# A conditional two-layer block on one core: the down product of the sample two steps back, moved from behind the fourth quarter of a step to between its second and third

## The chip, the cores and the metric

The kernel runs on one core of a Trainium2 chip. The metric is the device time of one execution in microseconds, the median of several runs. Its engines work side by side, each in the order of its own program, and wait for one another through semaphores: PE (the tensor engine: matmuls), ACT (ScalarE), DVE (VectorE), POOL (GpSimd) and SP (SyncE), the last two mostly starting DMA transfers here.

## The reference

A batch of 32 samples, each 128 rows by 512 columns in float32, goes through two layers with a residual.

```python
def layer0(x, w, W_base, b_base, As, Bs):            # 8 low-rank adapters of rank 16
    out  = einsum('btc,oc->bto', x, W_base) + b_base
    h    = einsum('btc,erc->bter', x, As)
    lora = einsum('bter,eor,be->bto', h, Bs, w)
    return out + lora * 2.0

def layer1(x, onehot, W_up, b_up, W_gate, b_gate, W_down, b_down):
    expert = argmax(onehot, axis=-1)                 # one of 8 experts for each sample
    up   = einsum('bsd,bhd->bsh', x, W_up[expert])   + b_up[expert]
    gate = einsum('bsd,bhd->bsh', x, W_gate[expert]) + b_gate[expert]
    hidden = silu(up) * gate                         # 128 x 1024
    return einsum('bsh,bdh->bsd', hidden, W_down[expert]) + b_down[expert]

x = x + layer0(x, cond, ...)
x = x + layer1(x, cond, ...)
```

## The kernel before

Every product is made of three matmuls. A float32 operand is split into a high part, rounded to the matmul's own type (ACT does that with a copy), and a low part, the rest (DVE subtracts); then high times high, high times low and low times high are added in a bank of PSUM (L990, L991, L992). All matmuls are 128 by 128 by 512 columns.

The first stage (to about 137 us) makes layer 0 for 8 groups of 4 samples and sorts the samples by expert, so that samples of one expert follow each other in runs. The second stage takes the 32 samples in that order, one in each step. In step s the sample s has four quarters on PE: up and gate of the first half of the hidden columns (quarters 0 and 1), up and gate of the second half (2 and 3). Each has 4 products, 12 matmuls. The down product of a sample, `down`, has 8 products, 24 matmuls, and works on `hid_split`, the hidden values brought back transposed through device memory, in high and low parts. It is made two steps later: step s makes `down(s - 2)`. I call it D.

The weights of one expert are 12 chunks of 128 x 1024: chunks 0 to 7 for the quarters (two for each), 8 to 11 for D. There is one set of high and one of low weights, so where the expert changes, chunks are converted in place, soon after their last use, and the step's order on ACT and DVE has fixed places for it (`switch`): chunks 0 and 1 for the next sample in the middle of a step, 2 to 4 at its end, 5 to 7 at the start of the sample's own step, 8 to 11 two steps later, ahead of its D. A word in a table tells for each sample which of these places are taken. POOL loads the raw chunks of the run after next as soon as a chunk has been converted.

The orders around the change, each engine's own:
- ACT in step s (L591): `hidden_high(s-2)` (L530, waits for the loaded hidden values and for D(s-3), which used the same buffer), `finish(s-3)` (L557, the result of D(s-3) out of PSUM), chunks 5 to 7, chunks 8 to 11, `silu` of the first half (L551), chunks 0 and 1 of the next, two seeds of PSUM banks with the bias (L514) and the high part of the next x (L509), `silu` of the second half, a seed, chunks 2 to 4 of the next, and `seed_gate`, the last seed, which waits for DVE's gated product of the second half.
- DVE in step s (L929): chunks 5 to 7, `seed_down(s-2)` (L847: residual plus bias into D's bank), `hidden_low(s-2)` (L873), chunks 8 to 11 (all conversions are at L765), `gated` of the first half (L859), its transposition (L866), chunks 0 and 1 of the next, the low part of the next x, `gated` of the second half, its transposition, chunks 2 to 4 of the next.
- SP in step s (L318): the result of s-3 out, the hidden values of s-1 in (L303, behind `hidden_low(s-2)`, one buffer), x of s+2 in, the residual of s-1 in (L282), the hidden values of s out.
- PE in step s (L1087): the four quarters, then D(s-2). D waits for `d_seeded` (seed_down), `hid_lo_ready` (hidden_low) and, chunk by chunk, `down_ready`. The quarters wait for `q_seeded`, `x1_lo_ready`, `early_ready` and `mid_ready`.

PE's loop holds two steps, an even and an odd one. Behind the last step the D of the last two samples follow.

Of the kernel before, what the change touches and what calls it, by code (L numbers as in the profile page):

```python
# [27 lines left out]
B, S, D = 32, 128, 512  # L28
# [40 lines left out]
def program(nc, x_t, cond_row, cond_t, l0_w, l0_b, l1_w, l1_b, out):  # L69
# [6 lines left out]
    with ExitStack() as ctx:  # L76
# [910 lines left out]
        def _(pe):  # L987
            def product(dst, still_hi, still_lo, moving_hi, moving_lo, first, last, onto=False):

                nc.tensor.matmul(dst, still_hi, moving_hi, start=first and not onto, stop=False, skip_group_check=onto)  # L990
                nc.tensor.matmul(dst, still_hi, moving_lo, start=False, stop=False, skip_group_check=onto)  # L991
                return nc.tensor.matmul(dst, still_lo, moving_hi, start=False, stop=last, skip_group_check=onto)  # L992
# [58 lines left out]
            def weights_low(s, c):  # L1051

                ready, size, index = group_of(c, early_ready, mid_ready, down_ready)
                pe.wait_ge(ready, s * size + (index + 1))

            def quarter(s, n, q):

                if q == 0:

                    pe.wait_ge(x1_lo_ready, s + 1)  # L1060

                pe.wait_ge(q_seeded, s * 4 + (q + 1))
                for c in range(2 * q, 2 * q + 2):
                    weights_low(s, c)
                    for k in range(2 * (c % 2), 2 * (c % 2) + 2):
                        f = slice(k * P, (k + 1) * P)
                        fl = slice(D + k * P, D + (k + 1) * P)
                        w = slice((4 * q + k) * N, (4 * q + k + 1) * N)
                        got = product(q_ps[q][:, :], x1_split[n][:, f], x1_split[n][:, fl], w_hi[:, w], w_lo[:, w],
                                      k == 0, k == KD - 1, onto=True)  # L1070
                    got.then_inc(ug_used, 1)

            def down(s, n, hi=hid_hi, lo=hid_lo, last=False):

                pe.wait_ge(d_seeded, s + 1)
                pe.wait_ge(hid_lo_ready, s + 1)
                for c in range(DN):
                    if last and c == DN // 2:
                        pe.wait_ge(hid_lo_ready, s + 2)
                    weights_low(s, UG + c)  # L1080
                    for k in range(2 * c, 2 * c + 2):
                        f = slice(k * P, (k + 1) * P)
                        w = slice((2 * UG + k) * N, (2 * UG + k + 1) * N)
                        got = product(d_ps[n][:, :], hi[:, f], lo[:, f], w_hi[:, w], w_lo[:, w], k == 0, k == KH - 1, onto=True)
                    got.then_inc(down_used, 1)

            def step(s, n):  # L1087

                for q in range(4):
                    quarter(s, n, q)  # L1090
                down(s - 2, n)

            for s in range(2):
                for q in range(4):
                    quarter(s, s, q)
            with pe.Fori(1, B // 2) as i:
                step(i * 2, 0)
                step(i * 2 + 1, 1)
            down(B - 2, 0, tail_hi[0], tail_lo[0])
            down(B - 1, 1, tail_hi[1], tail_lo[1], last=True)  # L1100

# [39 lines left out]
```

## Time and profile before

| | |
|---|---|
| median of 3 runs | 664.59 us (664.27 to 665.94) |
| the profiled execution | 664.68 us, its span 663.0 us |
| PE busy | 657.1 us of the span, 99%, 2888 matmuls |
| DVE busy | 366.3 us, 55% |
| ACT busy | 299.7 us, 45% |
| DMA | 146.49 MB, 221 GB/s over the span |

The span is the time from the first to the last instruction of the one execution that the profiler recorded. Times in rows are microseconds from the span's start unless marked ns. In a row of the order of time, "x3" means three such instructions merged, and the bracket says how long the engine had been idle before and for what. Matmuls overlap: a matmul's own length, 0.39 us, is more than the distance to the next one's start, and it is the distance that counts. The chain of work that ended last runs on PE for 98% of the span.

### The profile page before, as it was taken

How to read it: one execution, taken by the hardware profiler on the slowest of the kernel's cores; microseconds unless marked ns; L12 is line 12 of the kernel's file. 1: busy time of each engine (PE TensorE's matmuls, PEld its weight loads, DVE VectorE, ACT ScalarE, POOL GpSimd, SP SyncE). 2: the span in 40 equal slices, each digit the busy share in tenths (PEclk: the TensorE clock that was granted, in tenths of full speed). 3: DMA queues.
4: the chain of work that ended last, by engine and by line, in shares of the span. 5: the costliest groups of instructions: out<-in, count | busy, mean ns of one | idle time of the engine just before them, and what ended most of it. 6: DMA issues, size and time to landing. Idle time of an engine off the chain costs nothing.

```text
span 663.0 us, 11227 instructions
## 1 busy us (share of the span) xinstructions
PE 657.1 (99%) x2888; PEld 541.3 (82%) x2888; DVE 366.3 (55%) x505; ACT 299.7 (45%) x434; POOL 54.3 (8%) x109
## 2 busy tenths in 40 slices
PE   8999999999999999999999999999999999999997
PEld 5888888888888888888888888888888888888886
DVE  4878887652257364736334636334748494635634
ACT  5222333322366354636334635335557574536533
POOL 0000000003002100200000300000303030100000
PEclk9999999999999999999999999999999999999999
DMA  8487988738968955786335885335889899743332
GB/s 284 126 253 247 306 268 267 214 122 256 335 219 273 304 179 177 259 287 190 111 111 174 277 278 172 111 111 191 288 274 369 293 355 327 250 154 117 105 119 86
DMA packets 79907, 146.49 MB, mean 221 GB/s; under 512 B 7185, under 2 KB 44818, under 8 KB 77970
## 3 DMA queue, kind: packets, MB, share of 16 engines
q1 hardware_dynamic: 60528, 82.73, 39.3%
q0 software_dynamic: 13888, 54.53, 24.6%
q10 hardware_dynamic: 5474, 9.06, 3.9%
q14 instruction: 14, 0.11, 0.1%
q8 instruction: 3, 0.05, 0.0%
HBM read 104.35 MB, written 41.94 MB: 221 GB/s over the span
## 4 chain that ended last, share of the span: by engine, by line
PE 98%; DMA 1%; SPq 0%; ACT 0%; DVE 0%; issue 0%
PE bank L990 33%; PE bank L992 33%; PE bank L991 33%; DMA l_raw<-l_w 1%; SPq L232 0%; DVE l_lo L765 0%; ACT l_hi L451 0%; SPq L229 0%; ACT row L557 0%
## 5 line engine op out<-in xcount | busy, mean ns | idle before, releaser
L514 ACT ACTIVATE bank<-bias 128x512 f32 (+1 forms) x128 | 76.6, 600 | 99.3 <-DVE hidden L859 74.9
L990 PE MATMUL bank<-w_hi,x_split_even 128*128 128x512 f32 x256 | 99.6, 389 | 0.0
L991 PE MATMUL bank<-w_lo,x_split_even 128*128 128x512 f32 x256 | 99.6, 389 | 0.0
L992 PE MATMUL bank<-w_hi,x_split_even 128*128 128x512 f32 x256 | 99.6, 389 | 0.0
L990 PE MATMUL bank<-w_hi,x_split_odd 128*128 128x512 f32 x256 | 99.6, 389 | 0.0
L991 PE MATMUL bank<-w_lo,x_split_odd 128*128 128x512 f32 x256 | 99.6, 389 | 0.0
L992 PE MATMUL bank<-w_hi,x_split_odd 128*128 128x512 f32 x256 | 99.6, 389 | 0.0
L990 PE MATMUL bank<-w_hi,hid_split 128*128 128x512 f32 x240 | 93.4, 389 | 0.0
L991 PE MATMUL bank<-w_lo,hid_split 128*128 128x512 f32 x240 | 93.4, 389 | 0.0
L992 PE MATMUL bank<-w_hi,hid_split 128*128 128x512 f32 x240 | 93.4, 389 | 0.0
L530 ACT ACTIVATE hid_split<-late 128x1024 fp32r<-128x1024 f32 x30 | 31.9, 1062 | 131.7 <-PE bank L992 77.3
L859 DVE TENSOR_TENSOR hidden<-bank,early 128x512 f32<-128x512 f32 x64 | 44.1, 688 | 78.4 <-PE bank L992 78.4
L847 DVE TENSOR_TENSOR bank<-row,bias 128x512 f32<-128x512 f32 x32 | 22.4, 699 | 98.1 <-DMA row<-nat_scratch 66.7
L765 DVE TENSOR_TENSOR w_lo<-raw,w_hi 128x1024 fp32r<-128x1024 f32 x54 | 63.2, 1209 | 17.8 <-ACT w_hi L569 17.4
L990 PE MATMUL bank<-x_hi,l_hi 128*128 128x512 f32 x159 | 62.0, 390 | 1.0 <-DVE l_lo L765 1.0
L991 PE MATMUL bank<-x_lo,l_hi 128*128 128x512 f32 x159 | 61.9, 389 | 0.0
L992 PE MATMUL bank<-x_hi,l_lo 128*128 128x512 f32 x159 | 61.9, 389 | 0.0
L873 DVE TENSOR_TENSOR hid_split<-late,hid_split 128x1024 fp32r<-128x1024 f32 x30 | 36.7, 1222 | 37.8 <-ACT hid_split L530 37.8
L991 PEld LDWEIGHTS bank<-w_lo,x_split_even 128*128 128x128 f32 x256 | 48.0, 188 | 10.0
L991 PEld LDWEIGHTS bank<-w_lo,x_split_odd 128*128 128x128 f32 x256 | 48.0, 188 | 10.0
L990 PEld LDWEIGHTS bank<-w_hi,x_split_even 128*128 128x128 f32 x256 | 48.0, 188 | 10.0
L992 PEld LDWEIGHTS bank<-w_hi,x_split_odd 128*128 128x128 f32 x256 | 48.0, 188 | 10.0
(118 smaller groups left out, 879.2 us busy)
## 6 DMA issues: line engine op xcount, KB each, us to landing
raw<-l_w POOLq DMA_DIRECT2D x42, 512.0 KB, 5.7
raw_late<-l_w POOLq DMA_DIRECT2D x42, 512.0 KB, 8.8
late<-hid_scratch SPq DMA_DIRECT2D x124, 128.0 KB, 2.9
nat_scratch<-turned SPq DMA_DIRECT2D x32, 256.0 KB, 4.8
bias<-l_b POOLq DMA_DIRECT2D x8, 1024.0 KB, 6.9
hid_scratch<-late SPq DMA_DIRECT2D x16, 512.0 KB, 3.6
row<-nat_scratch SPq DMA_DIRECT2D x32, 256.0 KB, 3.1
out<-row SPq DMA_DIRECT2D x32, 256.0 KB, 2.1
```

Of the source, the lines that this page charges most:

```text
L514: nc.scalar.activation(q_ps[q][:, :], bias[:, bass.ds((run % 2) * BIAS + q * N, N)], ACT.Copy).then_inc(q_seeded, 1)
L530: nc.scalar.activation(hid_hi[:, :].rearrange("p (k i a) -> p i k a", k=KH, i=NQ), hid_t[:, :].rearrange("p (i k a) -> p i k a", k=KH, i=N ...
L765: return nc.vector.tensor_tensor(lo, whole, hi.bitcast(F32), ALU.subtract)
L847: nc.vector.tensor_tensor(d_ps[n][:, :].rearrange("t (k i a) -> t k i a", k=KD, i=NQ), resid[:, :].rearrange("t (i k a) -> t k i a", k=KD, ...
L859: nc.vector.tensor_tensor(hidden[:, :], q_ps[2 * half + 1][:, :], act_up[:, :], ALU.mult).then_inc(h_ready, 1)
L873: nc.vector.tensor_tensor(hid_lo[:, :].rearrange(by_quad, k=KH, i=NQ), hid_t[:, :].rearrange("p (i k a) -> p i k a", k=KH, i=NQ), hid_hi[: ...
L990: nc.tensor.matmul(dst, still_hi, moving_hi, start=first and not onto, stop=False, skip_group_check=onto)
L991: nc.tensor.matmul(dst, still_hi, moving_lo, start=False, stop=False, skip_group_check=onto)
L992: return nc.tensor.matmul(dst, still_lo, moving_hi, start=False, stop=last, skip_group_check=onto)
```

## The change

On PE, `down(s - 2, n)` stands between quarters 1 and 2 of the step instead of behind quarter 3. The loop ends one pair of steps earlier; step 30 is written out in the new order, step 31 in the old one, since its D of sample 29 keeps its place behind the fourth quarter. The orders of all other engines are the same.

```diff
             def step(s, n):
 
-                for q in range(4):
-                    quarter(s, n, q)
+                quarter(s, n, 0)
+                quarter(s, n, 1)
                 down(s - 2, n)
+                quarter(s, n, 2)
+                quarter(s, n, 3)
 
             for s in range(2):
                 for q in range(4):
                     quarter(s, s, q)
-            with pe.Fori(1, B // 2) as i:
+            with pe.Fori(1, B // 2 - 1) as i:
                 step(i * 2, 0)
                 step(i * 2 + 1, 1)
+            step(B - 2, 0)
+            for q in range(4):
+                quarter(B - 1, 1, q)
+            down(B - 3, 1)
             down(B - 2, 0, tail_hi[0], tail_lo[0])
             down(B - 1, 1, tail_hi[1], tail_lo[1], last=True)
```

PE's program before, at the end of the second quarter of an even step in the loop (bank6 is the second quarter's, bank7 the third's, bank4 the down product's; the bracket names the semaphores waited for):

```order
L991 MATMUL bank6<-w_lo_50,x1_split_even0_78 128x512
L992 MATMUL bank6<-w_hi_49,x1_split_even0_78 128x512
L1062 REGISTER_ALU
L1054 REGISTER_ALU [waits q_seeded]
L990 MATMUL bank7<-w_hi_49,x1_split_even0_78 128x512 [waits early_ready]
L991 MATMUL bank7<-w_lo_50,x1_split_even0_78 128x512
```

The same place now:

```order
L991 MATMUL bank6<-w_lo_50,x1_split_even0_78 128x512
L992 MATMUL bank6<-w_hi_49,x1_split_even0_78 128x512
L1075 REGISTER_ALU
L1054 ISA [waits hid_lo_ready,d_seeded]
L990 MATMUL bank4<-w_hi_49,hid_split0_90 128x512 [waits down_ready]
L991 MATMUL bank4<-w_lo_50,hid_split0_90 128x512
```

Here 24 matmuls of the down product and their three kinds of waits have come in ahead of the third quarter. PE's program before, at the end of the fourth quarter of that step (bank0):

```order
L991 MATMUL bank0<-w_lo_50,x1_split_even0_78 128x512
L992 MATMUL bank0<-w_hi_49,x1_split_even0_78 128x512
L1075 REGISTER_ALU
L1054 ISA [waits hid_lo_ready,d_seeded]
L990 MATMUL bank4<-w_hi_49,hid_split0_90 128x512 [waits down_ready]
```

And now, where the next step's first quarter (bank5) follows at once:

```order
L991 MATMUL bank0<-w_lo_50,x1_split_even0_78 128x512
L992 MATMUL bank0<-w_hi_49,x1_split_even0_78 128x512
L1060 REGISTER_ALU
L1062 ISA [waits x1_lo_ready]
L1054 ISA [waits q_seeded]
L990 MATMUL bank5<-w_hi_49,x1_split_odd0_88 128x512 [waits early_ready]
```

The 24 matmuls between the fourth quarter and the next step's first quarter are gone from there.

## Rows read from the trace of the kernel before

**Rows 1.** The page: busy time, share of the span and instructions of each engine

```profile
PE 657.1 (99%) x2888; PEld 541.3 (82%) x2888; DVE 366.3 (55%) x505; ACT 299.7 (45%) x434; POOL 54.3 (8%) x109
```

**Rows 2.** PE's waits: line waited for, us in total, times, longest

```profile
PE bank L1046 <- POOL warm L370: 1.5, 1, 1.5
PE bank L990 <- DVE l_lo L765: 1.0, 1, 1.0
PE bank L1006 <- ACT x_hi L447: 0.2, 1, 0.2
```

**Rows 3.** Order of time, first ten us: start, length, what, idle before

```profile
1.52 3.23 PE L1046 MATMUL bank<-warm 128*128 128x512 bf16 x8 [1.52 <-POOL warm L370]
...
8.79 0.83 DVE L765 TENSOR_TENSOR l_lo<-l_raw,l_hi 128x640 fp32r<-128x640 f32 x1 [0.65 <-ACT l_hi L451]
...
9.76 0.47 PE L990 MATMUL bank<-x_hi,l_hi 128*128 128x512 f32 x1 [0.95 <-DVE l_lo L765]
...
10.07 0.40 PE L991 MATMUL bank<-x_lo,l_hi 128*128 128x512 f32 x1
...
10.30 0.40 PE L992 MATMUL bank<-x_hi,l_lo 128*128 128x512 f32 x1
```

**Rows 4.** Order of time, PE: first matmuls of steps 5 and 6

```profile
207.79 0.39 PE L990 MATMUL bank<-w_hi,x_split_odd 128*128 128x512 f32 x1
...
224.11 0.39 PE L990 MATMUL bank<-w_hi,x_split_even 128*128 128x512 f32 x1
```

**Rows 5.** Order of time, ACT: end of step 11, start of step 12

```profile
317.76 0.60 ACT L514 ACTIVATE bank<-bias 128x512 f32 x1 [2.13 <-DVE hidden L859]
322.23 1.06 ACT L530 ACTIVATE hid_split<-late 128x1024 fp32r<-128x1024 f32 x1 [3.86 <-PE bank L992]
```

**Rows 6.** Order of time, DVE: end of step 11, start of step 12

```profile
316.95 0.69 DVE L859 TENSOR_TENSOR hidden<-bank,early 128x512 f32<-128x512 f32 x1 [0.98 <-PE bank L992]
...
319.99 0.70 DVE L847 TENSOR_TENSOR bank<-row,bias 128x512 f32<-128x512 f32 x1 [1.61 <-issue]
323.32 1.23 DVE L873 TENSOR_TENSOR hid_split<-late,hid_split 128x1024 fp32r<-128x1024 f32 x1 [2.63 <-ACT hid_split L530]
```

**Rows 7.** Order of time, DVE: end of step 4, start of step 5 (expert changes)

```profile
202.71 0.69 DVE L859 TENSOR_TENSOR hidden<-bank,early 128x512 f32<-128x512 f32 x1 [1.13 <-PE bank L992]
...
204.07 3.46 DVE L765 TENSOR_TENSOR w_lo<-raw,w_hi 128x1024 fp32r<-128x1024 f32 x3
210.51 1.23 DVE L765 TENSOR_TENSOR w_lo<-raw,w_hi 128x1024 fp32r<-128x1024 f32 x1 [2.99 <-ACT w_hi L569]
...
213.93 0.69 DVE L847 TENSOR_TENSOR bank<-row,bias 128x512 f32<-128x512 f32 x1
214.53 1.22 DVE L873 TENSOR_TENSOR hid_split<-late,hid_split 128x1024 fp32r<-128x1024 f32 x1
```

**Rows 8.** Order of time, ACT: the same stretch

```profile
201.09 2.94 ACT L569 ACTIVATE w_hi<-raw 128x1024 fp32r<-128x1024 f32 x3
...
207.99 1.06 ACT L530 ACTIVATE hid_split<-late 128x1024 fp32r<-128x1024 f32 x1 [3.47 <-PE bank L992]
...
209.43 1.05 ACT L569 ACTIVATE w_hi<-raw 128x1024 fp32r<-128x1024 f32 x1
```

**Rows 9.** Order of time, DVE: step 23, where down chunks are converted as well

```profile
508.29 1.22 DVE L873 TENSOR_TENSOR hid_split<-late,hid_split 128x1024 fp32r<-128x1024 f32 x1
509.42 4.62 DVE L765 TENSOR_TENSOR w_lo<-raw_late,w_hi 128x1024 fp32r<-128x1024 f32 x4
```

**Rows 10.** Order of time, ACT and DVE: step 2, the first down product's inputs

```profile
166.81 1.06 ACT L530 ACTIVATE hid_split<-late 128x1024 fp32r<-128x1024 f32 x1 [6.36 <-DMA late<-hid_scratch]
...
167.90 1.23 DVE L873 TENSOR_TENSOR hid_split<-late,hid_split 128x1024 fp32r<-128x1024 f32 x1 [5.98 <-ACT hid_split L530]
```

**Rows 11.** Order of time, DVE: hidden_low in steps 6 and 24

```profile
231.09 1.22 DVE L873 TENSOR_TENSOR hid_split<-late,hid_split 128x1024 fp32r<-128x1024 f32 x1
...
526.47 1.22 DVE L873 TENSOR_TENSOR hid_split<-late,hid_split 128x1024 fp32r<-128x1024 f32 x1
```

## The prediction, made before the changed kernel ran

> **What bounds the kernel now.** I read the busy shares first, then what the tensor engine (PE) waited for, then its matmuls in order of time, and last ScalarE (ACT) and VectorE (DVE) around single steps. PE is busy for 99% of the span, DVE for 55% and ACT for 45% [rows 1]. All its waits are three, 2.7 us together, and they lie in the first ten microseconds [rows 2]. So behind the start the kernel lasts as long as PE's matmuls, 0.227 us from one start to the next; there is no wait that a new order could remove. What is left to ask is whether PE still finds its inputs ready.
>
> I call the instant at which PE begins step s "A". Step 5 begins at 207.79 and step 6 at 224.11 [rows 4], 16.32 us for 72 matmuls; a quarter is 12 matmuls or 2.72 us, the down product D is 24 or 5.44 us. As PE never waits, all steps from 2 on are 16.32 us apart: three back from step 5 lies step 2 at 158.83, eighteen on lies step 23 at 501.55.
>
> **What the change moves.** Nothing is added or removed: 72 matmuls in each step before and after, and the tail is the same, so with all inputs in time the kernel would take the same 664.7 us. ACT, DVE, the DMA queues of SP and POOL keep their own orders. Moved are two distances on PE. D(s-2) began 10.88 us after A and now begins 5.44 us after it. And the fourth quarter of step s-1, which ended 5.44 us before A, now ends at A itself. Measured from the end of that quarter, D had 16.32 us of cover and has 5.44. That instant is the right origin, because DVE's gated product of the second half (L859) waits for this quarter, and everything that D needs stands behind it in DVE's and ACT's fixed order: the transposition, the conversions of a new expert's weights, seed_down, hidden_low, and on ACT seed_gate, then hidden_high. What was early and is freed: hidden_high(s-2) also waited for D(s-3), which is now over 5.44 us before A.
>
> **An ordinary step.** The fourth quarter of step 4 ended at 207.79 less 5.44, or 202.35, and the gated product that waits for it starts at 202.71, 0.36 us later [rows 4, 7]. ACT's seed starts 0.81 us behind the gated product and takes 0.60 [rows 5, 6]: A+1.77. From the start of hidden_high to the start of hidden_low are 1.09 us, and hidden_low takes 1.23 [rows 5, 6]: A+4.09. From the end of a DVE operation to the matmul that waited for it I take 0.14 us, from 9.62 to 9.76 at the start [rows 3]. Input ready at A+4.2 against 5.44: no wait. In even steps, at the loop's turn, DVE's seed_down starts 3.04 us after the gated product, behind a gap of 1.61 [rows 6], and ends at A+4.1; hidden_low then ends at A+5.2 to 5.3 and D is ready at A+5.4. That is no margin at all, and the register work between ACT's seed and hidden_high is hidden today under a wait for PE, so the trace does not price it: between 0 and DVE's own gap in that place, about 1.6 us. The first gives no wait, the second 0.4 us in each of 13 even steps, 5.2 us. The row nearest to it, the end of DVE's seed_down, puts D right at its due time, so I take little, 1.0 us in all.
>
> **A step in which the expert changes.** This is the cost. Three chunks of weights are converted after the gated product and three more before seed_down. In step 5 the rows are: gated at 202.71, three conversions ending at 207.53, three more with seed_down 3.42 us behind the first of them, hidden_low 0.60 us behind seed_down and 1.22 long [rows 7]. Before, DVE stood idle 2.99 us between the two groups, because chunk 5 waited for D and hidden_high on ACT; it won't now. ACT's chunks 2 to 4 start 1.46 us behind the third quarter (202.35 less 2.72 is 199.63, the row says 201.09) and take 2.94; the third quarter now ends at A-2.72, so they end at A+1.7. Behind them stand the seed, 0.6, and hidden_high; chunk 5 starts 1.44 us after hidden_high and takes 1.05 [rows 8]. That makes it ready at about A+4.7, before DVE is done with chunk 4 at A+5.2. So DVE runs through: 4.82 + 3.42 + 0.60 + 1.22 = 10.06 us, with 0.36 and 0.14 at the ends A+10.56 against 5.44. PE waits 5.1 us. The three-and-three pattern occurs seven times (DVE has seven such groups, of which [rows 7] show one), in steps 5, 9, 15, 21, 23, 25 and 30. In steps 23 and 25 a down chunk of the previous expert is due as well: D starts only behind its first conversion, 1.13 + 1.15 us after hidden_low begins [rows 9], so the wait is 6.2 us; the other three come every 1.15 us and D uses one each 1.36 us. Five waits of 5.1 and two of 6.2 are 37.9 us. A wait stops PE with the step's last two quarters and every later step behind it, and as PE has no idle time to give back, each is paid in full.
>
> **The start.** Hidden_high(0) waits 6.36 us for a load and runs at 166.81; hidden_low(0) ends at 169.13 [rows 10]. Neither depends on the moved product. D(0) had to start at 158.83 + 10.88 = 169.71, 0.4 us later; now it is due at 164.27 and can start at 169.27: 5.0 us.
>
> **Smaller terms.** In steps 7, 11, 17 and 27 only down chunks are converted. ACT: A+1.77, the first chunk 1.44 us after hidden_high begins, DVE 1.08 after that (209.43 to 210.51), 1.15 long, 0.14 to PE [rows 7 to 9]: A+5.58, 0.14 late, and before hidden_high the same unpriced register work, here without the loop's turn: I take 0.25 for it, half of DVE's gap as its upper end. That is 0.4 each, 1.6 us, ends 0 and 3.8. Loads: in the step behind a change the hidden rows and the residual landed late even before, behind 12 chunks of 512 KB. Step 6's hidden_low ended at 232.31 [rows 11], 24.5 us after step 5 began; with step 5 longer by 5.1 it is due 26.9 us after. SP's loads go out when hidden_low(3) is done, 2.4 us later than before, so it ends at 27 if the whole delay passes through, and at 24.5 if the queue is bound by bytes. In steps 24 and 26 the same sum gives up to 1.2 us each (527.69 less 501.55 is 26.1, plus up to 2.9 as the down chunks stand ahead too, against 27.96) [rows 11]. I take 1.0 us for all six, ends 0 and 3.6.
>
> **The clock after a wait.** The trace has no wait of 5 us on PE after the start. At the start, after idleness, eight bf16 matmuls of 512 columns took 3.23 us, 0.40 each, and those of the stages behind take 0.23, with 0.95 us of waiting in between [rows 2, 3]. 512 columns in 0.40 us are the lower level, 1.2 GHz, those in 0.23 the upper, 2.4. If a long wait brings the lower level back for as many matmuls, it costs 8 times 0.17 or 1.4 us; over eight waits 11.2 us, and nothing if it never does. 5 us lies between the two cases the trace has and near neither, so I take half, 5.6 us.
> The Trainium skill, "TensorE: Matmul & The Clock Gate", section "HAM oscillation — how this bites in real kernels", says that a wait for inputs between bursts of matmuls can drop the array to half rate, so that the next burst starts slow, each time anew. By it the sum would lie towards the 11.2 us, without it at 0; the rows above can't decide it. It speaks against this change, which turns a PE that never waits into one that waits eight times.
>
> **The sum.** 37.9 + 5.0 + 1.0 + 1.6 + 1.0 + 5.6 = 52.1 us on the profiled execution's 664.68 us (span 663.0 and 1.7 around it), which is 0.1 above the median of the runs, 664.59. That gives 716.8, rounded 717 us.
>
> **The rivals.**
> No clock loss: the same waits, but PE resumes at full rate. For it: the short waits at the start did so. 664.68 + 46.5 = 711 us.
> Full clock loss and late loads: every long wait is followed by slow matmuls, and the step behind each change waits again for its hidden rows. For it: hidden_high already waited 6.36 us for such a load at the start [rows 10]. Against: PE's own waits give the loads time. 42.9 + 1.0 + 1.6 + 3.6 + 11.2 = 60.3 us, 725 us; with the other terms at their ends too, 5.2 and 3.8, it is 731 us.
> Shorter waits: DVE's or ACT's work overlaps better than I add up, for instance the conversions of chunks 2 to 4 or the seed are partly done when the quarter ends. Against: their order is fixed behind the gated product. Two us less in each of eight waits and no clock loss give 695 us.
> Not slower: the moved product finds its inputs within 5.44 us everywhere. It is one mechanism: D(s-3) ends 5.44 us earlier, hidden_high waited for it, 3.86 us in the ordinary step [rows 5], and if the whole chain on ACT and DVE moved forward by that, nothing would be late and the time stays 664.7 us. It decides at 5.44 us from the quarter's end to hidden_low's end. For it: in ordinary steps that is what happens. Against: in a changing step 10.06 us of DVE's work lie behind the gated product, which can't move forward.
>
> **Chances.** Forecast (some waits cost clock) 45%, no clock loss 25%, full loss and late loads 20%, shorter waits 7%, not slower 3%. The range 706 to 730 us leaves out the last two and some of the third. No change is anything within 0.3%, which is what a measurement of this kernel can tell; only the last case reaches it, and 1% is left for a gain: faster 1%, same 2%, slower 97%.
>
> **What the profile after would show.** PE's waits should show about eight of 4.5 to 6.5 us, in front of L990 with hid_split and released by DVE's L873 (two by a w_lo conversion, L765), about 43 us in all; ordinary steps should still take 16.3 us, changing ones about 21.5. DVE should have no idle time between chunk 4 and chunk 5. Right behind each wait the matmuls show 0.4 or 0.23 us from start to start, which settles the clock term. The forecast is wrong in its core if PE's waits add up to less than 35 us, or if they come in steps without a change of expert.

## The result, and the profile after

| | before | after |
|---|---|---|
| median (runs) | 664.58 us (4) | 728.93 us (4: 727.1 to 729.95) |
| ratio | | 1.095, 95% interval 1.092 to 1.098 |
| the profiled execution's own time, and its span | 664.68, 663.0 us | 729.95, 728.3 us |

The change made the kernel 9.5% slower: 64 us. The forecast was 717 us, in a range of 706 to 730. The page's first part, busy time and share of the span, answers to [rows 1]:

```profile
PE 681.0 (94%) x2888; PEld 550.6 (76%) x2888; DVE 365.4 (50%) x505; ACT 297.8 (41%) x434; POOL 54.0 (7%) x109
```

The same 2888 matmuls are busy for 24 us more, and 41 us more of the span are idle on PE. DVE and ACT do the same work as before. PE's waits, which answer to [rows 2] (line waited for: us in total, times, longest):

```profile
PE bank L990 <- DVE hid_split L873: 29.0, 9, 5.5
PE bank L990 <- DVE w_lo L765: 11.3, 3, 5.5
PE bank L1046 <- POOL warm L370: 1.5, 1, 1.5
PE bank L990 <- DVE l_lo L765: 1.3, 1, 1.3
```

The two lines at the top are new: PE waits for the low part of the hidden values and for weight conversions. DVE in step 5, in order of time, answers to [rows 7]:

```profile
217.13 0.69 DVE L859 TENSOR_TENSOR hidden<-bank,early 128x512 f32<-128x512 f32 x1 [6.57 <-PE bank L992]
217.86 0.71 DVE L866 STREAM_TRANSPOSE late<-hidden 128x512 f32<-128x512 f32 x1
218.49 4.59 DVE L765 TENSOR_TENSOR w_lo<-raw,w_hi 128x1024 fp32r<-128x1024 f32 x4
223.00 2.36 DVE L765 TENSOR_TENSOR w_lo<-raw_late,w_hi 128x1024 fp32r<-128x1024 f32 x2
225.27 0.69 DVE L847 TENSOR_TENSOR bank<-row,bias 128x512 f32<-128x512 f32 x1
225.87 1.22 DVE L873 TENSOR_TENSOR hid_split<-late,hid_split 128x1024 fp32r<-128x1024 f32 x1
```

The 2.99 us of idle time between the two groups of conversions are gone, all six follow each other, and hidden_low ends at 227.09. Step 5 began at 216.78; the down product D, due 5.44 us later, begins at 227.33. PE's order of time there, the start of D:

```profile
227.33 0.79 PE L990 MATMUL bank<-w_hi,hid_split 128*128 128x512 f32 x1 [4.58 <-DVE hid_split L873]
227.92 0.63 PE L991 MATMUL bank<-w_lo,hid_split 128*128 128x512 f32 x1
228.34 0.63 PE L992 MATMUL bank<-w_hi,hid_split 128*128 128x512 f32 x1
228.77 0.63 PE L990 MATMUL bank<-w_hi,hid_split 128*128 128x512 f32 x1
```

Behind the first of them, which is 0.59 us ahead of the second, they come 0.43 us apart, and 0.23 us apart again from the tenth on. The bracket, 4.58 us, is less than the 5.11 us that D is late by. Of the difference 0.16 us is that a matmul's recorded end lies behind the next one's due start, and 0.37 us are lost earlier, in the second quarter:

```profile
219.27 0.39 PE L992 MATMUL bank<-w_hi,x_split_odd 128*128 128x512 f32 x1
219.73 0.50 PE L990 MATMUL bank<-w_hi,x_split_odd 128*128 128x512 f32 x1
220.07 0.40 PE L991 MATMUL bank<-w_lo,x_split_odd 128*128 128x512 f32 x1
```

That quarter also lost its cover: the fourth quarter now ends right ahead of the step, so DVE has only just converted the second quarter's first chunk (218.49 and some 1.2 us for one). It costs nothing here, as D would wait for it anyway.

The windows of the stretch from D's start on (length, busy time of PE, PEld, DVE, ACT, POOL, then the granted clock, DMA share and GB/s) show the clock:

```profile
227.30:230.90 3.60, 3.57 (x9) 2.87 (x10) 1.79 (x3) 0.60 (x1) 2.05 (x4) 0.53 1.00 365
230.90:234.50 3.60, 3.60 (x18) 2.97 (x17) 0.00 (x0) 0.00 (x0) 0.00 (x0) 1.00 1.01 339
```

A granted clock of 0.53 is about the lower of the two levels, 1.2 GHz, and 1.00 the upper. Read this way from PE's order of time, each step gives a late start of D (beyond the 5.44 us that two quarters take) and a length of D over 5.44 us:

| step | 2 | 5 | 9 | 15 | 21 | 23 | 25 | 30 | sum |
|---|---|---|---|---|---|---|---|---|---|
| D late by, us | 5.70 | 5.11 | 5.11 | 5.12 | 5.11 | 6.06 | 6.06 | 5.07 | 43.3 |
| D too long by, us | 2.74 | 1.71 | 2.48 | 2.25 | 2.10 | 1.96 | 1.82 | 1.62 | 16.7 |

The other steps lose 2.65 us by D's late start, 0.03 to 0.40 us each in 14 of them, and 2.1 us as D itself takes 0.08 to 0.18 longer there. The first stage was 0.55 us longer in this execution. 43.3 + 16.7 + 4.7 + 0.55 is 65.3 us, the difference of the spans.

### The profile page after: what moved, and what is told of

Read it like the earlier page. It is cut to its first block, busy times and chain, and to the rows that moved or that the text cites. A ratio compares the mean times of both kernels' runs of the same rounds, so it can differ in the third digit from the quotient of the medians.

```text
span 728.3 us, 11198 instructions
## 1 busy us (share of the span) xinstructions
PE 681.0 (94%) x2888; PEld 550.6 (76%) x2888; DVE 365.4 (50%) x505; ACT 297.8 (41%) x434; POOL 54.0 (7%) x109
## 4 chain that ended last, share of the span: by engine, by line
PE 82%; DVE 8%; issue 4%; DMA 3%; DVEq 2%; ACT 0%; SPq 0%
PE bank L990 28%; PE bank L991 27%; PE bank L992 27%; DVE w_lo L765 4%; DVE hid_split L873 2%; DMA late<-hid_scratch 1%; DVE hidden L859 1%; DMA hid_scratch<-late 1%; DVE bank L847 1%; DMA l_raw<-l_w 1%; DVEq L778 0%; DVEq L912 0%; DVEq L917 0%; DVEq L847 0%; DVE late L866 0%
## 5 line engine op out<-in xcount | busy, mean ns | idle before, releaser
L990 PE MATMUL bank<-w_hi,hid_split 128*128 128x512 f32 x240 | 103.2, 430 | 40.4 <-DVE hid_split L873 29.0
L551 ACT ACTIVATE early<-bank 128x512 f32<-128x512 f32 x64 | 37.9, 591 | 208.4 <-PE bank L992 208.4
L991 PE MATMUL bank<-w_lo,hid_split 128*128 128x512 f32 x240 | 99.5, 415 | 0.0
L992 PE MATMUL bank<-w_hi,hid_split 128*128 128x512 f32 x240 | 98.9, 412 | 0.0
L990 PEld LDWEIGHTS bank<-w_hi,hid_split 128*128 128x128 f32 x240 | 49.1, 205 | 59.3 <-issue 35.5
L990 PEld LDWEIGHTS bank<-w_hi,x_split_odd 128*128 128x128 f32 x256 | 48.0, 188 | 12.7 <-DVE w_lo L765 3.0
L992 PEld LDWEIGHTS bank<-w_hi,hid_split 128*128 128x128 f32 x240 | 48.7, 203 | 11.2
L991 PEld LDWEIGHTS bank<-w_lo,hid_split 128*128 128x128 f32 x240 | 49.2, 205 | 9.9
L992 PEld LDWEIGHTS bank<-w_hi,x_split_odd 128*128 128x128 f32 x256 | 48.1, 188 | 10.1
```

The lines of the kernel that those rows point to most:

```text
L551: nc.scalar.activation(act_up[:, :], q_ps[2 * half][:, :], ACT.Silu).then_inc(silu_ready, 1)
```

## The experiments

The theory after the result is that PE loses what D's inputs are late by, because the distance from the fourth quarter's end to D fell from 16.32 to 5.44 us, and each long wait also lowers PE's clock for the first matmuls behind it. The rivals: the matmuls behind a wait are slow by what DMA, DVE and ACT do just then; the loads and not DVE's order set the waits; the earlier D costs or gains something of its own. All edits are against the changed kernel unless said otherwise, and every ratio is against runs of the kernel before on the same chip, whose medians were 664.67 to 665.16 us.

**The clock: the wait filled with work.**

```diff
+                for _ in range(FILL.get(s, 0)):
+                    nc.tensor.matmul(bank[2][:, :], x1_split[n][:, 0:P], x1_split[n][:, 0:N], start=True, stop=True)
                 down(s - 2, n)
...
-            with pe.Fori(1, B // 2 - 1) as i:
-                step(i * 2, 0)
-                step(i * 2 + 1, 1)
-            step(B - 2, 0)
+            for s in range(2, B - 1):
+                step(s, s % 2)
```

The first of four such kernels has FILL = {2:25, 5:22, 9:22, 15:22, 21:22, 23:26, 25:26, 30:22}.

> PE's steps 2 to 30 are written out instead of looped, and in the eight steps with a long wait (2, 5, 9, 15, 21, 23, 25, 30) PE makes 22 to 26 extra matmuls of its own ahead of the down product, about as long as the wait; their result goes to an unused bank. Idle-clock theory: the down product starts when it did, but all its matmuls come every 0.227 us, so the 16.7 us of slow matmuls vanish: 728.9 - 16.7 = 712 us. Rival, that the matmuls behind a wait are slow because of what DMA, DVE and ACT do at that time: slow ones stay, 729 us.

Measured: 716.07 us (715.28 to 717.03), ratio 1.077 (1.075 to 1.078). Step 5 in PE's order of time:

```profile
219.52 5.15 PE L1094 MATMUL bank<-x_split_odd 128*128 128x512 f32 x22
224.51 0.39 PE L990 MATMUL bank<-w_hi,hid_split 128*128 128x512 f32 x1
224.73 0.39 PE L991 MATMUL bank<-w_lo,hid_split 128*128 128x512 f32 x1
```

D is as late as before, but runs at 0.23 us from the first matmul on, though DMA, DVE and ACT do the same beside it. No down product of this kernel has a slow matmul; that rival falls. The time is 4 us above the 712 expected: the 22 extra ones take 4.99 us, a little more than the wait, so D starts 0.3 us later in the changing steps, and the loads of the steps behind, with less time to land, are waited for longer (step 6 by 0.94 us, where it was 0.34).

The control has no extra matmul, only the steps written out:

> The same written-out steps without any extra matmul, to tell what writing out does by itself. Both theories: the changed kernel's time, 729 us, with eight waits of 5.1 to 6.1 us. If fetching the longer program cost something, it would show here as short waits of PE without a releaser.

727.62 us (two runs, ratio 1.094): writing out changes little, and the short waits got no longer. D is late by 4.98 us instead of 5.11 in steps 5, 9, 15 and 21, and all eight Ds are slow again, 18.3 us too long together.

**How long a wait does it.** Doses that leave a part of the wait idle:

> Written out, with extra matmuls that leave a part of each wait idle: steps 2, 5, 9, 15, 21, 23, 25, 30 have 16, 18, 12, 8, 4, 10, 14, 6 of them, so about 2.1, 1.0, 2.4, 3.3, 4.2, 3.8, 2.9, 3.7 us stay idle. Idle-clock theory: the down products start as before; those behind a short rest of idleness run at full rate, those behind a long one at 0.43 us a matmul, between 712 and 729 us in all. If only the presence of a wait mattered and not its length, all eight stay slow: 729 us.

719.98 us (two runs). Step 9, then step 15, at the start of D:

```profile
295.11 0.47 PE L990 MATMUL bank<-w_hi,hid_split 128*128 128x512 f32 x1 [1.64 <-issue]
295.42 0.40 PE L991 MATMUL bank<-w_lo,hid_split 128*128 128x512 f32 x1
...
399.79 0.50 PE L990 MATMUL bank<-w_hi,hid_split 128*128 128x512 f32 x1 [2.55 <-DVE hid_split L873]
400.10 0.62 PE L991 MATMUL bank<-w_lo,hid_split 128*128 128x512 f32 x1
400.52 0.63 PE L992 MATMUL bank<-w_hi,hid_split 128*128 128x512 f32 x1
```

Idle for 1.64 us, D is fast; idle for 2.55, eight matmuls come 0.43 us apart. Steps 2, 5 and 9 were fast, the other five slow. The doses swapped:

> The doses of extra matmuls swapped between the steps, to tell the length of the idle rest from its place: steps 2, 5, 9, 15, 21, 23, 25, 30 have 4, 8, 4, 12, 18, 20, 18, 14. Steps 15 and 21, slow with 8 and 4 extra ones, now rest idle for about 2.2 and 0.9 us, steps 5 and 9, fast with 18 and 12, for about 3.1 and 4.1. If the length decides, the down products of 2, 5 and 9 are slow and those of 15, 21, 23, 25 and 30 are fast: about 715 to 720 us. If the place decides, 5 and 9 stay fast and 15 and 21 slow.

717.85 us (two runs). Step 5 with 8 extra ones, then step 15 with 12:

```profile
225.19 0.67 PE L990 MATMUL bank<-w_hi,hid_split 128*128 128x512 f32 x1 [2.55 <-DVE hid_split L873]
225.66 0.63 PE L991 MATMUL bank<-w_lo,hid_split 128*128 128x512 f32 x1
...
404.30 0.47 PE L990 MATMUL bank<-w_hi,hid_split 128*128 128x512 f32 x1 [1.65 <-issue]
404.60 0.40 PE L991 MATMUL bank<-w_lo,hid_split 128*128 128x512 f32 x1
```

Steps 2, 5 and 9 are slow now, the others fast: the length decides, not the place. Only around 2 us do equal waits end differently, as the next experiment shows.

**D one quarter later.**

```diff
                 quarter(s, n, 1)
-                down(s - 2, n)
                 quarter(s, n, 2)
+                down(s - 2, n)
                 quarter(s, n, 3)
```

> The down product between the third and the fourth quarter, 2.72 us later than in the changed kernel. If the waits are only the distance between the fourth quarter's end and DVE's end, each shrinks by 2.72 us: 4 x 2.39, 2 x 3.34, 2.35 and 2.98, together 21.6 us, and the short waits of ordinary steps vanish. Without loss of clock behind waits that short: 664.6 + 21.6 + 0.6 = 687 us; with the 2.1 us each that the long ones cost: 704 us. Rival, that loads and not DVE's order set the waits: they don't shrink alike.

695.21 us (693.83 to 698.91), ratio 1.047 (1.043 to 1.051). The late starts were 2.38, 2.40, 2.39 and 2.40 us in steps 5, 9, 15 and 21, 3.34 twice, 2.36 in step 30 and 2.56 in step 2. The seven of the changing steps shrank by 2.71 to 2.73, so they are a distance and nothing else. Step 2's shrank by 3.14, as it hangs on a load whose landing moves from kernel to kernel. The short waits of ordinary steps went, but for 0.7 us in step 6 and 0.25 in step 22. The clock lay between my two cases. Of the four waits of the same length two were followed by slow matmuls and two not, here steps 5 and 9:

```profile
222.22 0.49 PE L990 MATMUL bank<-w_hi,hid_split 128*128 128x512 f32 x1 [1.86 <-DVE hid_split L873]
222.55 0.39 PE L991 MATMUL bank<-w_lo,hid_split 128*128 128x512 f32 x1
...
290.87 0.49 PE L990 MATMUL bank<-w_hi,hid_split 128*128 128x512 f32 x1 [1.86 <-DVE hid_split L873]
291.20 0.40 PE L991 MATMUL bank<-w_lo,hid_split 128*128 128x512 f32 x1
...
292.17 0.63 PE L992 MATMUL bank<-w_hi,hid_split 128*128 128x512 f32 x1
```

In step 9 the first five matmuls still come at about the full rate, and the fall follows behind them.

**D one quarter earlier** (`down(s - 2, n)` behind `quarter(s, n, 0)`).

> The down product between the first and the second quarter, 2.72 us earlier than in the changed kernel. Eight waits grow by 2.72 us each to 65 us together, and every ordinary step waits too: 1.5 us in the four plain odd ones, 2.9 in 17 others, together 55 us. With 2.1 us of slow matmuls behind each of the eight long waits: 664.6 + 65 + 55 + 17 = 802 us; if waits of 2.9 us cost clock as well, up to 35 us more.

831.3 us (two runs, ratio 1.25). The eight late starts grew to between 7.70 and 8.79 us, by 2.72 each but in step 2, where it is 2.0. Ordinary odd steps wait 1.4 to 2.0 us, the others mostly 2.5 to 3.1. Those of up to 1.6 us cost no clock, most of the longer ones did, so the time is above the 802 us of the first case.

**Step 2 in the old order.**

```diff
-            with pe.Fori(1, B // 2 - 1) as i:
+            for q in range(4):
+                quarter(2, 0, q)
+            down(0, 0)
+            step(3, 1)
+            with pe.Fori(2, B // 2 - 1) as i:
```

> Only step 2 keeps the old order, with the first down product behind the fourth quarter. Theory: this takes away the first wait (5.70 us) and its slow matmuls (2.74 us) and nothing else: 728.9 - 8.4 = 720.5 us. Rival, that a later step takes the loss over because the loads of the following samples are late: 724 to 729 us, with a new wait in step 3 or 4.

727.46 us (725.4 to 728.5), ratio 1.094, so the gain of 8.4 us did not come: it is 1.5 us between the medians, 4.6 between the two profiled executions. This one went the rival's way. D(0) starts at 169.74 without a wait, and the next D waits 2.85 us for an input that is late itself. DVE's seed_down needs the residual, and hidden_low stands behind it:

```profile
181.54 0.70 DVE L847 TENSOR_TENSOR bank<-row,bias 128x512 f32<-128x512 f32 x1 [9.02 <-DMA row<-nat_scratch]
...
183.47 0.47 PE L990 MATMUL bank<-w_hi,hid_split 128*128 128x512 f32 x1 [2.69 <-DVE hid_split L873]
```

In the changed kernel the same seed_down starts at 186.11 without a wait for the load, and D(1) at 189.58 on time: the pause in step 2 had covered it. Of the rest, part lies in the clock: in this execution the waits of steps 5 to 30, as long as ever, cost 15.4 us against 13.9 in the table above.

**DVE's order.**

```diff
-                if start != 0:
-                    switch(word, mid=range(EARLY, UG))
                 if start is None or start >= 2:
...
                     hidden_low(s - 2)
+                if start != 0:
+                    switch(word, mid=range(EARLY, UG))
```

> The changed kernel, but DVE makes seed_down and hidden_low ahead of the conversions of chunks 5 to 7 instead of behind them. DVE-order theory: in steps 5, 9, 15, 21 and 30 the down product is ready 3.4 us earlier, so those waits shrink from 5.1 to 1.7 us and their slow matmuls (10.2 us together) go; steps 23 and 25 stay at 6.1 us as a down chunk's conversion still comes last; the first wait stays: 728.9 - 17 - 10.2 = 702 us. Rival, that ACT or a load is next in line right behind: waits of 4 us or more stay, about 725 us.

701.48 us (699.37 to 703.9), ratio 1.057 (1.054 to 1.059). D is late by 1.8 us in steps 5, 9, 15, 21 and 30, with full rate behind the wait; steps 23 and 25 kept 6.07 and 6.06. DVE in step 5:

```profile
217.20 3.45 DVE L765 TENSOR_TENSOR w_lo<-raw,w_hi 128x1024 fp32r<-128x1024 f32 x3
220.57 0.69 DVE L847 TENSOR_TENSOR bank<-row,bias 128x512 f32<-128x512 f32 x1
221.17 1.22 DVE L873 TENSOR_TENSOR hid_split<-late,hid_split 128x1024 fp32r<-128x1024 f32 x1
```

The short waits of even steps vanished too, so they were made by DVE's register work on the switch ahead of seed_down, not by ACT's ahead of hidden_high.

**DVE's and ACT's order.** In steps with a switch DVE takes chunks 2 and 3, seed_down, hidden_low, then 8 to 11, 4, and 5 to 7; ACT takes 8 to 11 before 5 to 7. From DVE's part of the edit:

```diff
+                if start is None or start >= 3:
+                    switch(word, down=range(UG, CHUNKS))
+                if start != 0:
+                    switch(word, fourth=(4,), mid=range(EARLY, UG))
...
-                    switch(word, ends=range(2, EARLY))
+                    switch(word, ends=range(2, 4))
```

> As the last one, and also: DVE converts the down chunks, then chunk 4, then 5 to 7, all behind hidden_low, and ACT converts the down chunks ahead of 5 to 7. Theory: the waits in the seven changing steps shrink to 0.6 us, to 1.7 in steps 23 and 25, all without loss of clock; the first wait with its slow matmuls (8.4 us) and the short waits (4.7) stay: 664.6 + 3 + 3.4 + 8.4 + 4.7 + 0.6 = 685 us. If it comes to that, the whole loss was the distance in DVE's and ACT's orders, and what is left can't be below the kernel before. Rival: chunks 4 to 7 are late for the third and fourth quarter instead, over 690 us.

684.74 us (682.17 to 686.71), ratio 1.029 (1.026 to 1.032). In the five steps D is late by 0.46 to 0.58 us, and 0.37 to 0.46 of that is lost in the second quarter, not in front of D. But step 23 was late by 2.88 and step 25 by 4.42 us, with 2.83 more behind it, since there a load is next in line, as ACT's order of time shows:

```profile
553.80 1.06 ACT L530 ACTIVATE hid_split<-late 128x1024 fp32r<-128x1024 f32 x1 [3.37 <-DMA late<-hid_scratch]
```

The agreement with 685 us is partly chance: this loss and the short waits that went, which I had left in the sum, cancel.

**The third place with these orders: two misses.** Both kernels take the last one's orders with D in the third place, the second with steps 2 and 3 in the old order of PE.

> The down product between the third and the fourth quarter, with DVE's and ACT's new orders together. In the seven changing steps the inputs are ready 6.0 us (8.3 where a down chunk is due) after the fourth quarter's end, and the cover is 8.16 us: no wait, or one of 0.2. The first wait of 2.6 to 3 us with 1.7 us of slow matmuls stays: 664.7 + 4.5 to 5 = 669.5 us. Rival, that late loads take over in steps 3 and 22 to 27, as they did once in step 25: up to 676 us.

> As the last one, with steps 2 and 3 in the old order. If the whole loss is cover that is too short, nothing of it is left and the time is that of the kernel before, 664.7 us within 0.3%; if late loads wait behind, it stays 2 us or more above, and if the earlier down product gained anything by itself, it would show as less than 663 us.

709.50 us (ratio 1.068) and 707.22 us (1.064), worse than without the new orders. D itself was never late by more than 0.2 us. The waits had gone to the third quarter, which starts 5.44 us after the step when D no longer stands before it, and finds chunk 4 converted only behind hidden_low (behind the down chunks as well in steps 23 and 25, where it waits 5.5 us and more). In step 5 of the first:

```profile
220.23 0.50 PE L993 MATMUL bank<-w_hi,x_split_odd 128*128 128x512 f32 x1 [0.97 <-DVE w_lo L765]
```

In all, PE waited 28.7 us for conversions and for the signals that stand among them in DVE's program; 4.1 of that is step 2's, behind its late load. I had moved the conversions for one order of PE and kept them for another.

**The third place, fitted.** D is third again, with steps 2 and 3 in PE's old order. From step 4 on DVE takes chunks 2 to 5, seed_down, hidden_low, chunks 8 to 11, 6 and 7, and ACT the same chunks in the same order. DVE's part:

```diff
+                if start is None:
+                    switch(word, mid=(5,))
                 if start is None or start >= 2:
...
+                if start is None:
+                    switch(word, mid=(6, 7))
                 gated(s, 0, start == 0)
```

> The last two placed the conversions for the wrong quarter: with the down product third, the third quarter starts 5.44 us after the fourth of the step before, and chunk 4 was only ready after hidden_low. Here from step 4 on DVE and ACT take chunks 2, 3, 4, 5, then seed_down and hidden_low (ACT: hidden_high), then the down chunks, then 6 and 7; steps 2 and 3 keep the old order. If only the distance from each input's end to its matmul counts: D is ready 8.3 us after the fourth quarter against 8.16, 0.2 us in five steps, 9.5 against 8.16, 1.3 us in steps 23 and 25; chunks 6 and 7 are ready at 10.6 (15.2 in steps 23 and 25) against 13.6 and 15.0: 0.2 to 1 us more in two steps. 664.7 + 1 + 2.6 + 1 = 669 us, without slow matmuls. Rival, that the earlier down product costs something else too: over 672 us.

673.33 us (672.65 to 674.77), ratio 1.013 (1.011 to 1.015). PE's waits:

```profile
PE bank L998 <- DVE w_lo L769: 3.7, 4, 1.2
PE bank L1054 <- POOL warm L370: 1.5, 1, 1.5
PE bank L998 <- DVE x_split_even L769: 0.9, 2, 0.5
PE bank L998 <- DVE l_lo L769: 0.8, 1, 0.8
```

No matmul is slow. The loss by steps is 0.4 us in each of five changing steps, all of it in the second quarter, and 3.0 and 4.0 us in steps 23 and 25, where seven conversions meet: 9 us, the difference of the spans (671.7 against 663.0). I had expected 4.6; in these two steps the third quarter's chunks and the next step's x are late as well. The loss is again all in PE's waits for named inputs. An earlier D gains nothing by itself in any of these kernels, as PE had no idle time to win back, and none of the twelve beats the kernel before.

## Why the prediction was right or wrong

**The bound and what moves**: held. All extra time is PE's, in front of the moved product or in its slow first matmuls, and DVE's and ACT's work stayed the same.

**The changing steps**: forecast five waits of 5.1 and two of 6.2 us, 37.9 in all; the trace has 5.11, 5.11, 5.12, 5.11, 5.07, 6.06 and 6.06, or 37.6. The instant was right too: D ready 10.56 us after the step's start was the forecast, and step 5 shows 227.33 less 216.78. What the forecast left out is that the second quarter's chunks lost cover as well; its 0.37 us are part of D's 5.11. The order experiments show the cause, as putting hidden_low ahead of three conversions took 3.3 us off each wait and moving D by a quarter 2.72.

**The start**: 5.0 us forecast, 5.70 measured. The load of the hidden values landed later (hidden_high at 167.96 against 166.81 in [rows 10]; 0.55 us of this is the longer first stage). Nothing ahead of this load differs between the kernel before, the changed one and the one with step 2 in the old order, and yet hidden_high came 7.98, 8.58 and 7.67 us after the start of step 2: this input is good to about 1 us only. The forecast also did not see that taking this wait away gains little: it was partly cover for the next loads, and without it D was late by 2.85 us in step 3.

**Short waits**: forecast 1.0 + 1.6 + 1.0, measured 4.7 us, 2.1 of it not as waits but as D running 0.1 to 0.18 us too long behind them. ACT's register work, which I could not price, is nothing: in step 6, with an even number, hidden_high follows the seed at once:

```profile
241.10 0.60 ACT L514 ACTIVATE bank<-bias 128x512 f32 x1 [2.38 <-DVE hidden L859]
241.67 1.06 ACT L530 ACTIVATE hid_split<-late 128x1024 fp32r<-128x1024 f32 x1
```

**The clock after a wait**: this is the term that was mis-sized, and it is nearly the whole difference of 12 us. The step that failed is "so I take half, 5.6 us": measured are 16.7 us, three times as much, and above the upper end of 11.2 as well. Both factors were low. The clock fell after eight waits of eight and not after half; and a fall cost 1.62 to 2.74 us instead of 1.4, because I took the number of slow matmuls from the start (eight, all there were of that kind) and their spacing as the mean of a merged row, 0.40 us, where the rows behind the waits show 0.43. Here 7 to 13 were slow. The 5 us "between the two cases the trace has and near neither" should have stayed a range, not a midpoint. The Trainium skill, "TensorE: Matmul & The Clock Gate", section "HAM oscillation — how this bites in real kernels", says that each long enough wait for inputs makes the next burst of matmuls start slow anew. The trace agrees: eight long waits, eight slow starts.

**The rivals**: "full clock loss and late loads" named the right size by its clock part (725 us against 728.9); its other half, late loads behind each change, did not come in the changed kernel, but did where the pauses were shortened. "No clock loss" is the filled kernel, forecast 711 and measured 716. "Shorter waits" did not happen: no changing step was late by less than 5.07 us. "Not slower" failed where it was said it would, at the 10 us of DVE's work.

## What to carry to other kernels

Before a product is moved ahead on an engine that never waits, ask from which event its inputs' work really starts, and measure the new distance against that chain at the worst step, not at the ordinary one: here 4 us of work in most steps, but 10 where the weights change. An order of one engine is fitted to those of the others; two of these kernels got worse because conversions were placed for a different order of PE. And price a wait on the matmul engine at more than its length: those of 5 us cost 2 us more each in slow matmuls. A wait that is removed may also have hidden a load that then makes the next one: removing 8.4 us in step 2 won 1.5 us by the medians.

## What the runs showed of the hardware

The outcome of a pause for the clock is more regular than I had thought. The profiles of the changed kernel and of the twelve experiments have 115 waits of over 0.8 us on PE in the second stage (the bracket's idle time). Of those of 0.8 to 1.82 us, 31, none was followed by matmuls at the lower level. Of those of 1.83 to 2.69, 27, 16 were, among them waits of equal length (1.86, 1.86) with different outcomes. Of those of 2.78 us and more, 57, all were. Behind waits of 1.83 to 3.46 us the slow matmuls can begin a few matmuls late, as in step 9 of the kernel with D third; behind those of 3.7 us and more they always began at once. No run here shows what decides between equal waits.

A short wait costs a bit beyond itself: the first matmul after one comes 0.3 us before the second instead of 0.23, and D took about 0.13 us more.
